# A graph attention layer: a third buffer of gathered rows, edge features in two partition halves, six steps per loop turn

## The chip, the cores and the metric

The kernel runs on one core of one Trainium2 chip. The metric is the device time of one execution in microseconds (us), as the median of several runs. A profile is one further execution, recorded by the hardware profiler; its span runs from the first to the last instruction.

## What is computed

One layer of a graph network over 12500 nodes of 128 features and 400000 edges, sorted by their destination, each with 64 features. The reference, cut to what matters:

```python
h = relu(layernorm(x))                                # 12500 x 128
x_proj = concat([h[src], efeats], axis=1) @ W_proj.T + b   # one row of 128 per edge, 4 heads of 32
e = sum(x_proj * attn_vec, axis=-1)                   # 4 logits per edge
ex = exp(e - segment_max(e, dst)[dst])
alpha = ex / segment_sum(ex, dst)[dst]
h_neigh = segment_sum(x_proj * alpha, dst)
out = x + layernorm(relu((h_neigh + h) @ W_out.T + b_out)) * gamma + beta
```

## The kernel before, in words

A first stage normalizes the nodes and writes a table of 132 columns per node to DRAM: the projected row and its 4 logits. A last stage divides the sums by their denominators, scatters them, and does the output projection. Between them lies the edge stage, which this case is about.

The 400000 edges are 125 **steps** of 25 tiles of 128 edges. A step is worked in nine **chunks** of 3 tiles (the last has one). For step s:

- GpSimd gathers the 25 x 128 table rows by the indices `meta_sb` into a buffer `G`, one indirect DMA per tile (line 403), 25 a step.
- TensorE multiplies the edge features `ef_sb` (64 partitions x 3200) by `we` into PSUM (`edge_part`, line 491), one chunk ahead of its addition.
- VectorE adds that to the gathered rows, chunk by chunk (`add_chunk`, line 711).
- In the next period come the attention's running maxima and weights, a chain between VectorE, TensorE and ScalarE in the positions 0 to 5 (`attention`), then the weighting of the rows (`weight`, line 841), and ScalarE's 0/1 selection matrices (`select`).
- TensorE sums the weighted rows by destination (`sums`, line 539), and VectorE accumulates each tile's sum into `U` at an offset from `boff` (`accumulate`, line 861), which it holds in registers: `offsets` loads 25 of them.

The steps are software-pipelined. A **period** s has nine positions c. In it VectorE adds chunk c of step s; the attention is that of step s-1; the sums and accumulations run six positions late (LAG = 6): at positions 6 to 8 chunks 0 to 2 of step s-1, at positions 0 to 5 chunks 3 to 8 of step s-2. Each engine runs its own program in order. The periods 2 to 121 are a hardware loop of 30 turns of four (UNROLL = 4) on each engine, the others are written out. At the start of a turn VectorE loads the registers of the previous step's offsets once more.

`G`, `meta_sb`, `boff`, `ef_sb` and `seg_sb` have two buffers each, taken by turns. GpSimd's chunk c of step s waits until the sums of chunk c of step s-2 are done. SyncE's queue carries, for each step, the indices (after the additions of step s-2), the edge features (after the edge matmuls of s-2), the offsets (after the accumulations of s-2) and the ids for the cuts (`seg`, after the attention of s-2), in this order; a wait holds all that is behind it:

```python
sp.wait_ge(s_e, (s - 1) * CHUNKS)
sp.dma_start(ef_sb[q], ef[bass.ds(s, 1)]...)
sp.wait_ge(s_acc, (s - 1) * TILES)
sp.dma_start(boff[q][:], boff_dram[bass.ds(s, 1), :])
```

A count of (s - 1) * TILES says that all steps up to s-2 are done, and so for the other semaphores.

Of the kernel before, what the change touches and what calls it, by code (L numbers as in the profile page):

```python
# [22 lines left out]
P = 128  # L23
HEADS = 4
# [13 lines left out]
UNROLL = 4  # L38
# [12 lines left out]
def gnn_layer(nc, x, meta, seg, dq, ef, w_nat, w_t, b_proj, attn, wo_t, b_out, gamma, beta, out):  # L51
# [4 lines left out]
    assert 3 + UNROLL <= NS <= P and NC > GRP  # L56
# [3 lines left out]

    TURNS = (NS - 3) // UNROLL
    LEFT = range(2 + TURNS * UNROLL, NS)

    with ExitStack() as ctx:
# [20 lines left out]
        WK = max(2 * TILES * UW + 2 * SE, 4 * SE + 1, NC * D)  # L85
        work = sb("work", [P, WK])
        G = [work[:, q * TILES * UW:(q + 1) * TILES * UW].rearrange("p (t w) -> p t w", w=UW) for q in range(2)]
        ef_sb = [work[0:ED, 2 * TILES * UW + q * SE:2 * TILES * UW + (q + 1) * SE] for q in range(2)]
        ncrel_all = sb("ncrel_all", [P, TILES, NS])
        boff = [sb(f"boff{q}", [1, TILES], I32) for q in range(2)]  # L90
        meta_sb = [sb(f"meta{q}", [P, 3 * TILES], I32) for q in range(2)]
# [33 lines left out]
        we = sb("we", [ED, TW])  # L125
# [64 lines left out]
        s_meta = [sem(f"s_meta{q}") for q in range(2)]  # L190
        s_seg_in = [sem(f"s_seg_in{q}") for q in range(2)]
        s_off = [sem(f"s_off{q}") for q in range(2)]
        s_ef = [sem(f"s_ef{q}") for q in range(2)]
        s_gat = [[sem(f"s_gat{q}_{c}") for c in range(CHUNKS)] for q in range(2)]
# [60 lines left out]
        WLOADS = 9  # L255
# [32 lines left out]
        def _(sp):  # L288
# [8 lines left out]
            def loads(s, q):  # L297

                peel = isinstance(s, int)
                if not peel or s >= 2:  # L300
                    sp.wait_ge(s_add, (s - 1) * CHUNKS)
                    settle(sp)
                    sp.wait_ge(s_id, (s - 1) * 2)
                settle(sp)
                sp.dma_start(meta_sb[q][:], meta[bass.ds(s, 1)].rearrange("o p m -> (o p) m")).then_inc(s_meta[q], 16)
# [4 lines left out]
                if not peel or s >= 2:  # L310
                    sp.wait_ge(s_acc, (s - 1) * TILES)
                if peel and s == 0:
                    sp.wait_ge(s_boff, 16)
                settle(sp)
                sp.dma_start(boff[q][:], boff_dram[bass.ds(s, 1), :]).then_inc(s_off[q], 16)
# [17 lines left out]
            loads(0, 0)  # L333
            loads(1, 1)

            sp.wait_ge(s_u0, 1)
            sp.dma_start(cols_of(neigh, 0, NC), cols_in(U, 0, NC)).then_inc(s_z, 16)
            with nc.Fori(0, TURNS, engines=(sp.engine,), hint_back_edge=True) as k:
                for j in range(UNROLL):
                    loads(k * UNROLL + 2 + j, j % 2)  # L340
            for s in LEFT:
                loads(s, s % 2)
# [33 lines left out]
        def _(pool):  # L376
# [17 lines left out]
            def gathers(s, q, turn):  # L394

                pool.wait_ge(s_meta[q], (turn + 1) * 16)
                for c in range(CHUNKS):
                    if not isinstance(s, int) or s >= 2:

                        pool.wait_ge(s_agg, (s - 2) * TILES + chunk_tiles(c)[-1] + 1)  # L400
                    settle(pool)
                    for t in chunk_tiles(c):
                        pool.indirect_dma_start(G[q][:, t, 0:TW], None, table,  # L403
                                                bass.IndirectOffsetOnAxis(ap=meta_sb[q][:, t:t + 1], axis=0)
                                                ).then_inc(s_gat[q][c], 16)

            gathers(0, 0, 0)
            gathers(1, 1, 0)
            with nc.Fori(0, TURNS, engines=(pool.engine,), hint_back_edge=True) as k:
                for j in range(UNROLL):  # L410
                    gathers(k * UNROLL + 2 + j, j % 2, k * (UNROLL // 2) + 1 + j // 2)
            for s in LEFT:
                gathers(s, s % 2, s // 2)
# [12 lines left out]
        def _(pe):  # L426
# [4 lines left out]
            pe.matmul(ps[7][0:ED, 4:4 + HEADS], wnat[:, D:D + ED], ablk[:], start=True, stop=True)  # L431
# [50 lines left out]
            def edge_part(s, q, turn, c):  # L482
# [7 lines left out]
                for i, t in enumerate(chunk_tiles(c)):  # L490
                    mm = pe.matmul(bank[:, i * TW:(i + 1) * TW], ef_sb[q][:, t * P:(t + 1) * P], we[:],  # L491
# [35 lines left out]
            def sums(v, cc):  # L527
# [6 lines left out]
                for t in chunk_tiles(cc):  # L534
# [3 lines left out]
                    for b in range(2):  # L538
                        mm = pe.matmul(agg_ps[t % 3][:, b * UW:(b + 1) * UW],  # L539
                                       sel[cc % 3][:, t - cc * CT, b * P:(b + 1) * P],  # L540
                                       G[pe_slot[0]][:, t, :], start=True, stop=True)
                    mm.then_inc(s_agg, 1)

            pe_slot = [0]

            def period(s, q, turn, new=True, att=True, old=True, cur=True, more=True):

                for c in range(CHUNKS):
                    if c < LAG and old:
                        pe_slot[0] = q  # L550
                        sums(s - 2, c + CHUNKS - LAG)
                    if c >= LAG and cur:
                        pe_slot[0] = 1 - q
                        sums(s - 1, c - LAG)
# [8 lines left out]
            period(0, 0, 0, att=False, old=False, cur=False)  # L563
            period(1, 1, 0, old=False)
            with nc.Fori(0, TURNS, engines=(pe.engine,), hint_back_edge=True) as k:
                for j in range(UNROLL):
                    period(k * UNROLL + 2 + j, j % 2, k * (UNROLL // 2) + 1 + j // 2)
            for s in LEFT:
                period(s, s % 2, s // 2, more=s + 1 < NS)
            period(NS, NS % 2, 0, new=False, more=False)  # L570
            period(NS + 1, (NS + 1) % 2, 0, new=False, att=False, cur=False, more=False)
# [26 lines left out]
        def _(dve):  # L598
# [4 lines left out]
            def weight_columns(step):  # L603
# [6 lines left out]
                if step == 1:  # L610
                    dve.wait_ge(s_aw, 1)
                    dve.tensor_copy(wx[:, D:TW], ps[7][:, 0:HEADS]).then_inc(s_wc, 1)
                    dve.tensor_copy(we[:, D:TW], ps[7][0:ED, 4:4 + HEADS]).then_inc(s_wc, 1)
# [91 lines left out]
            def add_chunk(s, q, turn, c):  # L705

                ts = chunk_tiles(c)
                dve.wait_ge(s_gat[q][c], (turn + 1) * 16 * len(ts))
                dve.wait_ge(s_e, s * CHUNKS + c + 1)
                rows = G[q][:, ts[0]:ts[-1] + 1, 0:TW]  # L710
# [4 lines left out]
            def node_ids(s, q):  # L715
# [4 lines left out]
                cur, before = meta_sb[q][:, TILES:2 * TILES], meta_sb[q][:, 2 * TILES:3 * TILES]  # L720
                dve.tensor_tensor(started[:], cur, before, ALU.not_equal).then_inc(s_id, 1)
                if not peel or s >= 2:
                    dve.wait_ge(s_agg, (s - 1) * TILES)
                dve.wait_ge(s_id, 2 * s + 1)
                dve.tensor_tensor(G[q][:, :, UW - 1], started[:], cur, ALU.mult).then_inc(s_id, 1)
# [27 lines left out]
            def attention(u, q, c, part):  # L753
# [47 lines left out]
                if c == 5 and part == 0:  # L801
# [3 lines left out]
                    dve.tensor_copy(G[q][:, :, D:TW],  # L805
# [30 lines left out]
            def weight(q, c):  # L836

                ts = chunk_tiles(c)
                rows = G[q][:, ts[0]:ts[-1] + 1, 0:D].rearrange("p t (h d) -> p t h d", h=HEADS)
# [4 lines left out]
            def offsets(q, turn):  # L844

                dve.wait_ge(s_off[q], (turn + 1) * 16)
                settle(dve)
                return nc.values_load_multi_w_load_instructions(  # L848
                    boff[q][0:1, 0:TILES], engines=[dve.engine], min_val=0,
# [13 lines left out]
            def period(s, q, turn, offs, new=True, att=True, old=True, cur=True):  # L863

                if old and offs is None:
                    offs = offsets(q, turn - 1)
                for c in range(CHUNKS):
# [3 lines left out]
                    if c == LAG and cur:  # L873
                        if isinstance(s, int) and s == 1:
                            dve.wait_ge(s_z, 16)
                        offs = offsets(1 - q, turn - 1 + q)
# [5 lines left out]
                    if att:  # L882
                        attention(s - 1, 1 - q, c, 0)

                    if c + 1 < LAG and old:
                        weight(q, c + 1 + CHUNKS - LAG)
                    if c + 1 >= LAG and cur:
                        weight(1 - q, c + 1 - LAG)
                    if att:
                        attention(s - 1, 1 - q, c, 1)  # L890
                    if len(tiles) > 1:
                        accumulate(v, tiles[1], offs)
                    if att:
                        attention(s - 1, 1 - q, c, 2)
                    if new:
                        add_chunk(s, q, turn, c)
                    if att:
                        attention(s - 1, 1 - q, c, 3)
                    if len(tiles) > 2:
                        accumulate(v, tiles[2], offs)  # L900
                    if att:
                        attention(s - 1, 1 - q, c, 4)
                    if new and c == 5:
                        node_ids(s, q)
# [4 lines left out]
            period(0, 0, 0, None, att=False, old=False, cur=False)  # L909
            period(1, 1, 0, None, old=False)  # L910
            with nc.Fori(0, TURNS, engines=(dve.engine,), hint_back_edge=True) as k:
                for j in range(UNROLL):
                    offs = period(k * UNROLL + 2 + j, j % 2, k * (UNROLL // 2) + 1 + j // 2, offs if j else None)
            for i, s in enumerate(LEFT):
                offs = period(s, s % 2, s // 2, offs if i else None)
            offs = period(NS, NS % 2, NS // 2, offs, new=False)
            period(NS + 1, (NS + 1) % 2, (NS + 1) // 2, offs, new=False, att=False, cur=False)
# [53 lines left out]
        def _(act):  # L971
# [8 lines left out]
            act.dma_start(we[:, 0:D], w_t[D:D + ED, :]).then_inc(s_w, 16)  # L980
# [67 lines left out]
            def attention(u, q, step):  # L1048
                if step == 0:
                    act.wait_ge(s_add, (u + 1) * CHUNKS)  # L1050
                    if not isinstance(u, int) or u >= 1:
                        act.wait_ge(s_lt, u)
                    act.copy(lc[:].rearrange("p (h t) -> p h t", h=HEADS),  # L1053
                             G[q][:, :, D:TW].rearrange("p t h -> p h t")).then_inc(s_lc, 1)
# [9 lines left out]
            def period(s, q, new=True, att=True, old=True, cur=True):  # L1064
                for c in range(CHUNKS):
# [5 lines left out]
                    if att and c in (0, 4, 5):  # L1071
                        attention(s - 1, 1 - q, {0: 0, 4: 2, 5: 3}[c])
# [3 lines left out]
            period(0, 0, att=False, old=False, cur=False)  # L1076
            period(1, 1, old=False)
            with nc.Fori(0, TURNS, engines=(act.engine,), hint_back_edge=True) as k:
                for j in range(UNROLL):
                    period(k * UNROLL + 2 + j, j % 2)  # L1080
            for s in LEFT:
                period(s, s % 2)
            period(NS, NS % 2, new=False)
# [59 lines left out]
```

## Time and profile before

| | us |
|---|---|
| three runs | 4312.2, 4312.49, 4326.35 |
| median | 4312.49 |
| span of the profiled execution | 4329.8 |
| TensorE, VectorE, GpSimd, ScalarE busy in it | 3628.9, 3110.1, 3084.7, 2395.0 |
| first gather starts at | 113.59 |
| last gather starts at | 4099.64 |

The page of the profile lists busy time by engine, then the costliest groups of instructions with their mean time and the idle time ahead of them with what ended it. "Issue" is time in which an engine waited for nothing that the profile shows. PE is TensorE (PEld its weight loads), DVE VectorE, ACT ScalarE, POOL GpSimd, SP SyncE (SPq its queue). The gathers' time on GpSimd is the writing of descriptors; the rows land later. PEclk is the granted share of TensorE's full clock.

### The profile page before, as it was taken

The page shows a single profiled execution, that of the slowest core. Times are in us where ns is not written, and L with a number is a line of the kernel's source. Part 1 is how long each engine was busy: PE and PEld are TensorE (multiplying, and loading weights), DVE is VectorE, ACT ScalarE, POOL GpSimd, SP SyncE. Part 2 cuts the span into 40 slices and gives each one's busy share as a digit, 9 for nine tenths or more (in the row PEclk, how much of TensorE's full clock was granted, in tenths as well). Part 3 has the DMA queues.
Part 4 walks back from the last instruction along what each step waited for, and adds up shares of the span by engine and source line. Part 5 has one row for each costly group of instructions (what it writes and reads, how often), then busy time and mean ns, then how long its engine had stood idle before and what let it go on. Part 6 is the DMA issues. An engine that isn't in the chain of part 4 may idle for free.

```text
span 4329.8 us, 90216 instructions
## 1 busy us (share of the span) xinstructions
PE 3628.9 (84%) x21236; PEld 3160.5 (73%) x21236; DVE 3110.1 (72%) x9489; ACT 2395.0 (55%) x5081; POOL 3084.7 (71%) x3232
## 2 busy tenths in 40 slices
PE   4688888888888888888888888888888888888868
PEld 3577777777777777777777777777777777777757
DVE  6577777777777777777777777777777777777755
ACT  5355555555555555555555556555555555555534
POOL 0777777777777777777777777777777777777655
PEclk9678878877888888878887888888878788788878
DMA  5533333333333333333333333333333333333244
GB/s 134 150 80 88 77 78 86 78 78 86 77 80 85 79 87 81 83 83 78 88 79 80 87 79 87 79 88 79 82 84 79 85 79 78 87 79 85 68 117 122
DMA packets 204876, 374.56 MB, mean 87 GB/s; under 512 B 74705, under 2 KB 138850, under 8 KB 196495
## 3 DMA queue, kind: packets, MB, share of 16 engines
q0 software_dynamic: 103136, 217.81, 20.9%
q1 hardware_dynamic: 100202, 154.02, 14.9%
q14 instruction: 235, 1.93, 0.2%
q10 hardware_dynamic: 1282, 0.46, 0.1%
q8 instruction: 21, 0.34, 0.0%
HBM read 346.20 MB, written 25.88 MB: 86 GB/s over the span
## 4 chain that ended last, share of the span: by engine, by line
PE 46%; issue 15%; DVE 13%; DMA 10%; POOL 10%; DVEq 3%; ACT 1%; POOLq 0%; SPq 0%; ACTq 0%
PE ps L539 29%; PE ps L491 12%; POOL work L403 9%; DMA work<-table_dram,meta 9%; DVE U L861 5%; DVE ext L764 1%; DVE work L841 1%; DVEq L848 1%; DVE work L711 1%; DVEq L861 1%; DVE suf L750 1%; DVE ccomp L777 1%; DVE carry L773 1%; PE ps L525 1%; POOL neigh_dram L420 1%
## 5 line engine op out<-in xcount | busy, mean ns | idle before, releaser
L403 POOL DMA_INDIRECT work<-table_dram,meta x3125 | 2955.9, 946 | 1088.5 <-issue 917.9
L539 PE MATMUL ps<-work,selmem 128*128 128x133 f32 x12500 | 2188.3, 334 | 197.9 <-DVE U L861 98.4
L539 PEld LDWEIGHTS ps<-work,selmem 128*128 128x128 f32 x12500 | 1930.2, 233 | 337.9 <-DVE U L861 252.6
L861 DVE TENSOR_TENSOR U<-U,ps 128x266 f32 x3125 | 1327.4, 425 | 628.2 <-PE ps L539 536.5
L1045 ACT ACTIVATE selmem<-selmem 128x768 f32<-128x768 f32 x1125 | 895.3, 796 | 1302.0 <-PE ps L539 1275.8
L1039 ACT ACTIVATE selmem<-iota,ncrel 128x256 f32<-128x256 f32 x3125 | 1354.6, 493 | 1.3 <-issue 1.3
L491 PE MATMUL ps<-we,work 64*128 64x132 f32 x6250 | 1197.3, 332 | 38.0 <-DVE work L711 26.5
L491 PEld LDWEIGHTS ps<-we,work 64*128 64x128 f32 x6250 | 952.3, 222 | 224.6 <-issue 103.7
L711 DVE TENSOR_TENSOR work<-work,ps 128x396 f32<-128x396 f32 x1125 | 590.3, 525 | 190.4 <-DMA work<-table_dram,meta 186.1
L841 DVE TENSOR_TENSOR work<-work,ps 128x384 f32<-128x384 f32 x1125 | 576.3, 512 | 0.0
L525 PE MATMUL ps<-r,hot 1*128 1x4 f32 x250 | 60.9, 312 | 165.9 <-DVE r L817 163.1
L525 PEld LDWEIGHTS ps<-r,hot 1*128 1x128 f32 x250 | 50.0, 247 | 192.6 <-DVE r L817 189.1
L512 PE MATMUL ps<-ident,ccomp 1*100 1x1 f32 x250 | 28.6, 181 | 192.2 <-DVE ccomp L777 192.2
L827 DVE TENSOR_SCALAR fac<-ps 128x4 f32<-128x4 f32 x125 | 20.3, 162 | 226.7 <-issue 226.7
L512 PEld LDWEIGHTS ps<-ident,ccomp 1*100 1x100 f32 x250 | 21.6, 125 | 213.1 <-issue 213.1
L420 POOL DMA_INDIRECT neigh_dram<-U,rowi x98 | 122.0, 1245 | 75.4 <-DVE U L937 46.1
L1062 ACT ACTIVATE rr<-dr 1x4 f32<-1x4 f32 x125 | 25.5, 204 | 243.9 <-DVE dr L812 188.4
L1059 ACT ACTIVATE pt<-dd 100x128 f32<-100x128 f32 x125 | 38.7, 310 | 172.5 <-DVE dd L794 172.5
L620 DVE BATCH_NORM_STATS2 stats<-selmem 128x6 f32<-128x128 f32 x98 | 21.4, 281 | 84.0 <-ACT selmem L1096 84.0
L582 PE MATMUL ps<-ident,h 128*128 128x128 f32 x196 | 45.4, 320 | 35.0 <-DMA U<-neigh_dram 35.0
L1053 ACT COPY lc<-work 128x100 f32<-128x100 f32 x125 | 45.8, 366 | 47.6 <-DVE work L711 46.4
L764 DVE COPY ext<-ps 1x400 f32<-1x400 f32 x125 | 69.3, 554 | 0.0
(110 smaller groups left out, 1945.6 us busy)
## 6 DMA issues: line engine op xcount, KB each, us to landing
work<-in_ef SPq DMA_DIRECT2D x125, 800.0 KB
work<-table_dram,meta POOLq DMA_INDIRECT x3125
seg<-in_seg SPq DMA_DIRECT2D x125, 50.8 KB
neigh_dram<-U SPq DMA_DIRECT2D x1, 6272.0 KB, 25.4
U<-neigh_dram SPq DMA_DIRECT2D x24, 256.0 KB, 2.9
out_h<-selmem SPq DMA_DIRECT2D x24, 256.0 KB, 2.3
table_dram<-U SPq DMA_DIRECT2D x4, 1320.0 KB, 6.7
meta<-in_meta SPq DMA_DIRECT2D x125, 37.5 KB
```

Of the source, the lines that this page charges most:

```text
L403: pool.indirect_dma_start(G[q][:, t, 0:TW], None, table, bass.IndirectOffsetOnAxis(ap=meta_sb[q][:, t:t + 1], axis=0)).then_inc(s_gat[q][c ...
L420: pool.indirect_dma_start(neigh, bass.IndirectOffsetOnAxis(ap=rowi[:, b:b + 1], axis=0), U[:, b * UW:b * UW + D], None, bounds_check=N - 1 ...
L491: mm = pe.matmul(bank[:, i * TW:(i + 1) * TW], ef_sb[q][:, t * P:(t + 1) * P], we[:], start=True, stop=True)
L512: mm = pe.transpose(sm_ps[0:GH, 400 + i:401 + i], ccomp[0:1, i * GH:(i + 1) * GH], ident[0:1, 0:1])
L525: pe.matmul(sm_ps[:, 404:404 + HEADS], hot[0:1, :], r1[0:1, :], start=True, stop=True).then_inc(s_rf, 1)
L539: mm = pe.matmul(agg_ps[t % 3][:, b * UW:(b + 1) * UW], sel[cc % 3][:, t - cc * CT, b * P:(b + 1) * P], G[pe_slot[0]][:, t, :], start=True ...
L711: dve.tensor_tensor(rows, rows, e_ps[(q * CHUNKS + c) % 2][:, 0:len(ts) * TW].rearrange("p (t w) -> p t w", w=TW), ALU.add).then_inc(s_add, 1)
L764: dve.tensor_copy(ext[0:1, :, :, 1:TILES + 1], sm_ps[0:1, 0:4 * GH].rearrange("o (k h t) -> o k h t", k=4, h=HEADS)).then_inc(s_car, 1)
L841: dve.tensor_tensor(rows, rows, w.unsqueeze(3).to_broadcast([P, len(ts), HEADS, HD]), ALU.mult).then_inc(s_f, 1)
L861: dve.tensor_tensor(two, two, agg_ps[t % 3][:, 0:2 * UW], ALU.add).then_inc(s_acc, 1)
L1039: act.activation(dist[par][:, i, :], iota[:], ACT.Abs, bias=ncrel[q][:, t:t + 1]).then_inc(s_dist, 1)
L1045: act.activation(sel[cc % 3][:, 0:len(ts), :], dist[par][:, 0:len(ts), :], ACT.Relu, bias=1.0, scale=-1.0).then_inc(s_sel, 1)
```

## The change

- `G`, `meta_sb` and `boff` get a third buffer (SLOTS_G = 3), with semaphores of their own. Step s uses buffer s mod 3; the gathers of chunk c wait for the sums of chunk c of step s-3.
- The edge features of even steps lie in partitions 0 to 63 and those of odd steps in partitions 64 to 127 of the same columns; `we` is held twice, in both halves, and the matmuls of a step use the half of its features. One more weight load and one more small matmul at the start fill it.
- SyncE's loads are in another order. The indices are loaded one step earlier in the queue (`load_meta(s + 1)` at the head of `loads(s)`), with the same condition for a step's indices as the third buffer allows: additions and node ids of step s-3. Then come the edge features, the cut ids, and last the offsets, which wait for the accumulations of step s-3.
- The write of the node ids into `G` waits for the sums of step s-3 in place of s-2.
- The loop does six periods per turn (UNROLL = 6, a multiple of 2 and 3) in 20 turns, periods 3 to 122.

The other buffers stay at two, and every arithmetic instruction of a step is as it was. The diff, cut to its core:

```diff
-UNROLL = 4
+UNROLL = 6
+SLOTS_G = 3
+PRE = 3
...
-        WK = max(2 * TILES * UW + 2 * SE, 4 * SE + 1, NC * D)
+        GW = SLOTS_G * TILES * UW
+        WK = max(GW + SE, 4 * SE + 1, NC * D)
...
+        ef_sb = [work[q * ED:(q + 1) * ED, GW:GW + SE] for q in range(2)]
...
-        we = sb("we", [ED, TW])
+        we = sb("we", [2 * ED, TW])
...
+            def load_meta(s, g):
+
+                if not isinstance(s, int) or s >= SLOTS_G:
+                    sp.wait_ge(s_add, (s - 2) * CHUNKS)
+                    settle(sp)
+                    sp.wait_ge(s_id, (s - 2) * 2)
+                settle(sp)
+                sp.dma_start(meta_sb[g][:], meta[bass.ds(s, 1)].rearrange("o p m -> (o p) m")).then_inc(s_meta[g], 16)
+
+            def loads(s, q, g):
 
                 peel = isinstance(s, int)
...
+                if not peel or s + 1 < NS:
+                    load_meta(s + 1, (g + 1) % SLOTS_G)
                 if not peel or s >= 2:
                     sp.wait_ge(s_e, (s - 1) * CHUNKS)
                 settle(sp)
                 sp.dma_start(ef_sb[q], ef[bass.ds(s, 1)].rearrange("o d e -> (o d) e")).then_inc(s_ef[q], 16)
-                if not peel or s >= 2:
-                    sp.wait_ge(s_acc, (s - 1) * TILES)
...
                 sp.dma_start(seg_sb[q][:], seg[bass.ds(s, 1)].rearrange("o r e -> (o r) e")).then_inc(s_seg_in[q], 16)
+                if not peel or s >= SLOTS_G:
+                    sp.wait_ge(s_acc, (s - 2) * TILES)
+                if peel and s == 0:
+                    sp.wait_ge(s_boff, 16)
+                settle(sp)
+                sp.dma_start(boff[g][:], boff_dram[bass.ds(s, 1), :]).then_inc(s_off[g], 16)
...
-            def gathers(s, q, turn):
+            def gathers(s, g, turn):
+                pool.wait_ge(s_meta[g], (turn + 1) * 16)
                 for c in range(CHUNKS):
...
+                    if not isinstance(s, int) or s >= SLOTS_G:
+
+                        pool.wait_ge(s_agg, (s - SLOTS_G) * TILES + chunk_tiles(c)[-1] + 1)
...
-                    mm = pe.matmul(bank[:, i * TW:(i + 1) * TW], ef_sb[q][:, t * P:(t + 1) * P], we[:],
+                    mm = pe.matmul(bank[:, i * TW:(i + 1) * TW], ef_sb[q][:, t * P:(t + 1) * P], we[q * ED:(q + 1) * ED, :],
                                    start=True, stop=True)
```

## Rows read from the trace of the kernel before

**Rows 1.** The page: its head and part 1, busy us, share and instructions

```profile
span 4329.8 us, 90216 instructions
...
PE 3628.9 (84%) x21236; PEld 3160.5 (73%) x21236; DVE 3110.1 (72%) x9489; ACT 2395.0 (55%) x5081; POOL 3084.7 (71%) x3232
```

**Rows 2.** The page, part 5: count, busy us, mean ns, idle before, releaser

```profile
L403 POOL DMA_INDIRECT work<-table_dram,meta x3125 | 2955.9, 946 | 1088.5 <-issue 917.9
L539 PE MATMUL ps<-work,selmem 128*128 128x133 f32 x12500 | 2188.3, 334 | 197.9 <-DVE U L861 98.4
...
L861 DVE TENSOR_TENSOR U<-U,ps 128x266 f32 x3125 | 1327.4, 425 | 628.2 <-PE ps L539 536.5
...
L711 DVE TENSOR_TENSOR work<-work,ps 128x396 f32<-128x396 f32 x1125 | 590.3, 525 | 190.4 <-DMA work<-table_dram,meta 186.1
...
L827 DVE TENSOR_SCALAR fac<-ps 128x4 f32<-128x4 f32 x125 | 20.3, 162 | 226.7 <-issue 226.7
```

**Rows 3.** Timeline of GpSimd, start: start us, us, engine, line, idle before

```profile
113.59 1.16 POOL L403 DMA_INDIRECT work<-table_dram,meta  x1 [57.34 <-issue]
...
145.02 0.94 POOL L403 DMA_INDIRECT work<-table_dram,meta  x1 [0.30 <-issue]
...
207.44 0.94 POOL L403 DMA_INDIRECT work<-table_dram,meta  x1 [0.30 <-issue]
```

**Rows 4.** Timeline at the end of the gathers, GpSimd and VectorE

```profile
4099.64 0.94 POOL L403 DMA_INDIRECT work<-table_dram,meta  x1 [0.30 <-issue]
...
4105.23 0.29 DVE L711 TENSOR_TENSOR work<-work,ps 128x132 f32<-128x132 f32 x1
```

**Rows 5.** Waits, 247 to 4050 us: us in total, times, longest

```profile
POOL work L403 <- issue: 820.0, 2652, 1.2
...
POOL work L403 <- PE ps L539: 160.5, 311, 3.9
...
DVE work L711 <- DMA work<-table_dram,meta: 154.2, 129, 3.6
...
PEld ps L491 <- issue: 85.1, 358, 0.2
```

**Rows 6.** Timeline of VectorE: the first additions of steps 4 and 122

```profile
247.40 0.56 DVE L711 TENSOR_TENSOR work<-work,ps 128x396 f32<-128x396 f32 x1
...
4014.65 0.56 DVE L711 TENSOR_TENSOR work<-work,ps 128x396 f32<-128x396 f32 x1
```

**Rows 7.** Windows, two undisturbed steps: busy by engine, PEclk, DMA share, GB/s

```profile
698.60:731.40 32.80, 30.54 (x158) 26.95 (x158) 23.43 (x71) 16.30 (x35) 21.68 (x23) 0.69 0.31 76
1726.30:1756.20 29.90, 26.08 (x165) 22.99 (x165) 23.05 (x72) 18.18 (x39) 21.44 (x23) 0.86 0.35 83
```

**Rows 8.** Timeline of step 76, around an edge-feature load

```profile
2562.03 0.94 POOL L403 DMA_INDIRECT work<-table_dram,meta  x1 [0.31 <-PE ps L539]
...
2564.64 0.57 DVE L711 TENSOR_TENSOR work<-work,ps 128x396 f32<-128x396 f32 x1 [1.17 <-DMA work<-table_dram,meta]
...
2564.87 0.50 SPq L309 DMA_DIRECT2D work<-in_ef  x1
...
2565.78 0.94 POOL L403 DMA_INDIRECT work<-table_dram,meta  x1 [0.31 <-issue]
...
2572.60 0.57 DVE L711 TENSOR_TENSOR work<-work,ps 128x396 f32<-128x396 f32 x1 [3.13 <-DMA work<-table_dram,meta]
```

**Rows 9.** Windows of 3 us, same columns, ahead of and in the burst

```profile
2559.00:2562.00 3.00, 2.63 (x20) 2.05 (x18) 2.83 (x11) 2.07 (x5) 2.12 (x3) 1.00 0.18 45
...
2568.00:2571.00 3.00, 3.00 (x13) 2.53 (x13) 1.43 (x5) 1.85 (x4) 2.12 (x3) 0.50 0.92 185
```

**Rows 10.** Timeline of VectorE: first accumulation of a turn

```profile
2109.09 0.43 DVE L861 TENSOR_TENSOR U<-U,ps 128x266 f32 x1 [2.68 <-issue]
```

**Rows 11.** DMA queues of instructions, 600 to 3900, then 0 to 600

```profile
q14 instruction: 181, 1.48, 0.2%
...
q8 instruction: 9, 0.15, 0.1%
```

More of the change, by code:

```diff
@@ L55, in gnn_layer @@
     FULL = N // P
-    assert 3 + UNROLL <= NS <= P and NC > GRP
+    assert PRE + UNROLL <= NS <= P and NC > GRP
     NG = -(-NC // GRP)
@@ L430, in _ @@
             pe.matmul(ps[7][:, 0:HEADS], wnat[:, 0:D], ablk[:], start=True, stop=True)
-            pe.matmul(ps[7][0:ED, 4:4 + HEADS], wnat[:, D:D + ED], ablk[:], start=True, stop=True)
+            for i in range(2):
+                pe.matmul(ps[7][i * ED:(i + 1) * ED, 4:4 + HEADS], wnat[:, D:D + ED], ablk[:], start=True, stop=True)
             pe.wait_ge(s_wc, 2)
@@ L540, in sums, with period @@
                                        sel[cc % 3][:, t - cc * CT, b * P:(b + 1) * P],
-                                       G[pe_slot[0]][:, t, :], start=True, stop=True)
+                                       G[g][:, t, :], start=True, stop=True)
                     mm.then_inc(s_agg, 1)
-            pe_slot = [0]
-            def period(s, q, turn, new=True, att=True, old=True, cur=True, more=True):
+            def period(s, q, g, turn, new=True, att=True, old=True, cur=True, more=True):
                 for c in range(CHUNKS):
                     if c < LAG and old:
-                        pe_slot[0] = q
-                        sums(s - 2, c + CHUNKS - LAG)
+                        sums(s - 2, (g - 2) % SLOTS_G, c + CHUNKS - LAG)
                     if c >= LAG and cur:
-                        pe_slot[0] = 1 - q
-                        sums(s - 1, c - LAG)
+                        sums(s - 1, (g - 1) % SLOTS_G, c - LAG)
                     if new and c + 1 < CHUNKS:
@@ L751, in scan, with attention @@
                                            ALU.add, ALU.max).then_inc(chain, 1)
-            def attention(u, q, c, part):
+            def attention(u, q, g, c, part):
                 later = not isinstance(u, int) or u >= 1
@@ L842, in weight, with offsets @@
                                   ALU.mult).then_inc(s_f, 1)
-            def offsets(q, turn):
-                dve.wait_ge(s_off[q], (turn + 1) * 16)
+            def offsets(g, fill):
+                dve.wait_ge(s_off[g], (fill + 1) * 16)
                 settle(dve)
                 return nc.values_load_multi_w_load_instructions(
-                    boff[q][0:1, 0:TILES], engines=[dve.engine], min_val=0,
+                    boff[g][0:1, 0:TILES], engines=[dve.engine], min_val=0,
                     max_val=(BLK - 1) * UW,
@@ L875, in period @@
                             dve.wait_ge(s_z, 16)
-                        offs = offsets(1 - q, turn - 1 + q)
+                        offs = offsets(g1, fill - (g < 1))
                         rescale(s - 1, offs[0])
@@ L1046, in select, with attention @@
                                bias=1.0, scale=-1.0).then_inc(s_sel, 1)
-            def attention(u, q, step):
+            def attention(u, g, step):
                 if step == 0:
```

152 lines of the change are left out of this document (73 added, 79 removed).

## The prediction

> **What bounds the kernel now.** I read the page first, for its busy shares: TensorE 84%, the others 55 to 72% [rows 1]. No engine is full, so the bound is a ring of waits or an engine whose time between instructions isn't counted. The page's costliest groups name it: GpSimd's gathers, 3125 of 946 ns with 1088.5 us idle before them, nearly all put down to "issue" [rows 2]. Next I read GpSimd's timeline. At the start, where nothing holds it, the gathers at 145.02 and 207.44 us are 50 apart: one per 1.248 us, 0.94 of work and 0.30 of issue [rows 3]. A step has 25 gathers, so GpSimd alone can't do a step faster than 31.2 us. From the first gather to the last it took 4099.64 - 113.59 = 3986.05 us for 3124 intervals [rows 3, 4], against 3124 x 1.2484 = 3900.0 at the free pace. GpSimd is thus 98% of the way to its own bound, and **86.0 us is all that another buffer can win in the gather phase**.
>
> Third, the waits between 247 and 4050 us [rows 5]. Both ends wait for each other: GpSimd for TensorE's sums (160.5 us over 311 gathers; 0.30 of each is the issue time it pays anyway, so 160.5 - 93.3 = 67 us), VectorE's additions for a gather's DMA (154.2 us). GpSimd's own issue idle is 820.0 - 2652 x 0.30 = 24 us above the free pace. 67 + 24 = 91 agrees with the 86.
>
> That pair of waits is what too few buffers look like. The gather of chunk c of step s waits for the sums of chunk c of step s-2. By TensorE's order (LAG = 6 of 9 chunks) those come at position c-3 of step s, three chunks before the addition that wants the new rows. So a slow stretch of TensorE stops GpSimd, and the lateness comes back to VectorE. The steps do vary: two without any wait on a gather took 32.80 us at a granted clock of 0.69 and 29.90 us at 0.86 (a mix of the two levels, 1.2 and 2.4 GHz) [rows 7].
>
> **How fast is the rest without gathers?** The additions that open steps 4 and 122 are 4014.65 - 247.40 = 3767.25 us apart over 118 steps: 31.93 us each [rows 6]. VectorE's waits for gathers are 154.2 / 118 = 1.31 us of that [rows 5]. If all comes back, the engines' own step is 30.62 us; if none does, 31.93. GpSimd needs 31.2. I take a value near 30.7. VectorE runs its instructions in order, and the accumulations and weightings behind a blocked addition are what TensorE's sums wait for, so little of the wait is hidden. Against it: the mean of the two undisturbed steps is 31.35. But lateness is what spares a step the wait, so slow steps are over-represented among them. GpSimd stays the bound if over 0.73 of the 1.31 us comes back.
>
> **The change, part by part.**
> Third buffer of rows, indices and offsets. A gather now needs the sums of step s-3, which come at position c-3 of step s-1: it may run 12 chunks (some 42 us) ahead of its addition in place of 3 chunks (some 10.6 us). The largest swing seen between two undisturbed steps is 2.9 us [rows 7], so GpSimd should hardly ever be held: the 67 us go. Of the 24 us of extra issue idle, waits for the index load are part, and that load now goes out a step earlier; I let half stay, +12 us, bounds 0 and 24.
>
> The loads on SyncE's queue. The index load of step s+1 goes ahead of the edge features of s; the offsets, whose wait for the accumulations of step s-2 held the whole queue to the fifth chunk of the step, go last and wait for s-3. Behind that wait stood the cut ids, the next indices and the 800 KB of edge features. So now the feature load leaves at the end of the step before, some five chunks earlier. It matters because it is a burst: features issued at 2564.87, DMA share 0.92 in 2568 to 2571 against 0.18 ahead of it [rows 8, 9]. The last gather of a chunk issued at 2562.03 was added at 2564.64, 1.7 us after its end (2562.97); that of the next chunk, issued at 2565.78 and done at 2566.72, at 2572.60, 5.9 us after [rows 8]. The burst doesn't slow GpSimd, only the landing. After the change it falls on chunks 0 to 2. A gather that is well ahead hides 4.2 us more of landing; one at GpSimd's heels doesn't, and VectorE then trails GpSimd by that amount, once, as a constant and not per step, since GpSimd doesn't wait for it. Cost between 0 and 5 us, at the end; I take 0. If the cover is gone, that is, if GpSimd had to wait, each step would pay up to 4.2.
>
> Six steps per turn. A turn's first step loads the 25 offsets once more: VectorE idles 2.68 us at the accumulation of 2109.09 [rows 10]; the regular load of offsets costs 226.7 / 125 = 1.81 [rows 2]. 20 turns for 30 save 10 x 1.81 = 18 us of VectorE, or 0.15 us a step: 30.5 in place of 30.6. On the path only if the engines bound; with GpSimd as the bound it is worth 0. The bodies grow by half, which is a rival below.
>
> Edge features in partitions 64 to 127 on odd steps, weights loaded twice. Same count and shape of matmuls. No row shows matmuls in the upper half; the nearest is the 0.24 us of idle ahead of an edge group's weight load now (85.1 us over 358 groups [rows 5]). Bounds: 0, and one more such idle per group, 9 x 0.24 = 2.2 us a step on TensorE; nothing below 0, as all groups of a step use one half. I take 0, as the switch between 64 and 128 rows is there either way. The Trainium skill (TensorEngine Tiling (Array Packing), Key Properties) says that changing the tiling mode drains the engine and changing only the tile doesn't, which no row here can separate; it would make this 0 too.
>
> One more small load and two small matmuls at the start: an entry of SyncE's queue takes 0.50 us [rows 8], so +0.5 for one of ScalarE's, bounds 0 and 1. The looser wait of the node ids (sums of s-3) removes nothing: the last of the sums it waited for is accumulated at the head of the same position.
>
> **Sum.** First gather 113.6 + 0.5; gathers 3900.0 + 12; from the last gather to the end 4329.8 - 4099.64 = 230.2, unchanged [rows 1, 4]. Together 4256.3 us, 73.5 less than the profiled 4329.8. The profiled execution is 17.3 above the median of 4312.49 (one of the three runs is 4326.35); I take the difference off the median: **4239 us**. The bounds of the costs give 4239 - 12 - 0.5 - 3 (the last addition comes 5.6 us after the last gather starts [rows 4]; 0.94 + 1.7 = 2.6 would do) = 4223, and 4239 + 12 + 0.5 + 5 = 4257.
>
> **Rivals.**
> A, GpSimd bounds (above): 4239, own range 4223 to 4257. For it: 31.2 lies above 30.6. Chance 0.58.
> B, the engines bound. Less than 0.73 us of the wait comes back, and a step takes 31.35 to 31.75: TensorE's or the attention's chain was nearly as late as the gathers. 4312 - 124 x (31.93 - step) is 4240 to 4290, and 4265 at 31.55. For it: the slow step of 32.80 had no gather wait at all [rows 7]. Then VectorE's waits for gathers vanish and GpSimd's for sums stay. Chance 0.22.
> C, nothing to measure: the waits only change their name, or SyncE's order holds the indices back so that the third buffer isn't filled ahead; 4291 to 4334. Against it: the index load of step s+1 waits only for additions of step s-2. Chance 0.08.
> D, slower, by the clock. Place: chunks 2 to 7 of a step, where TensorE waits for the attention's chain. At the low level for that stretch a step is 32.80 in place of 29.90 [rows 7]. The feature burst now falls on the chunks just ahead of it, and an addition that is late there leaves TensorE with less to do. The price is 2.9 us for each step that turns slow; it decides from the point where the engines' mean step passes 31.93 + 0.17, that is (32.1 - 29.9) / 2.9 = 76% of the steps slow; at 90%, 32.5 x 125: 4312 + 71 = 4383. Chance 0.07.
> E, code loading. The trace shows 181 packets on instruction queue 14 between 600 and 3900 us, about 7 per turn of four steps, and none on queue 8, which had 9 before that [rows 11]: one engine's body is loaded again every turn, another's isn't. The engine of the larger body (TensorE, 12500 / 125 = 100 matmuls recorded a step at line 539 alone, and as many weight loads [rows 2]) may start to be reloaded with six steps in it. Price by the nearest row: VectorE's turn start beyond the offsets, 2.68 - 1.81 = 0.87 us [rows 2, 10], if TensorE's clock falls with it one slow step, 2.9: 3.8 us a turn, 0.63 a step, 31.1: still under 31.2, and no cost. At twice that a step is 30.5 + 1.26 = 31.75: 4290. Chance 0.05.
> By the Trainium skill (Runtime: NRT & Kernel Launch, Instruction fetch mechanics), TensorE's instruction memory holds 2048 instructions and a taken branch to a target outside the window stalls; that is the rule that speaks against six steps.
>
> **Chances and range.** Within 0.5% (21.6 us) is about what a measurement can't tell from no change. A, B and E give faster, 0.85, of which 0.03 go to "same" for B's upper edge: 0.82; same 0.03 + 0.08 = 0.11; slower 0.07. A and B hold 0.80, so the range is 4223 to 4291.
>
> **What the profile after would show.** Right: gathers 1.25 us apart nearly throughout, from first to last 3900 to 3925 us; GpSimd's waits for sums near nothing; VectorE's for gathers still there or larger, moved to where the burst then falls. Step time 31.2 to 31.4. Wrong: GpSimd still held by sums (B), a mean clock well below 0.81 (D), packets on queue 8 in the loop and idle at turn starts (E), or a last addition far behind the last gather.

## The result and the profile after

| | before | after |
|---|---|---|
| median, us (4 runs each) | 4319.42 | 4252.69 |
| lowest to highest | 4312.2 to 4328.75 | 4249.28 to 4255.73 |
| span of the profiled execution | 4329.8 | 4247.5 |
| mean granted clock in it | 0.814 | 0.822 |

The ratio is 0.9849, 95% interval [0.9822, 0.9877]: 1.5% faster. The forecast was 4239, its range 4223 to 4291.

The page of the kernel after: its head, parts 1 and 3 (the two instruction queues), and from part 5 the groups that answer to [rows 2].

```profile
span 4247.5 us, 89801 instructions
...
PE 3566.4 (84%) x21238; PEld 3121.8 (73%) x21238; DVE 3095.2 (73%) x9489; ACT 2396.7 (56%) x5081; POOL 3079.0 (72%) x3232
...
q8 instruction: 215, 3.52, 0.4%
q14 instruction: 305, 2.49, 0.2%
...
L414 POOL DMA_INDIRECT work<-table_dram,meta x3125 | 2954.7, 946 | 1009.3 <-issue 902.7
L552 PE MATMUL ps<-work,selmem 128*128 128x133 f32 x12500 | 2138.9, 330 | 202.5 <-DVE U L871 102.6
...
L871 DVE TENSOR_TENSOR U<-U,ps 128x266 f32 x3125 | 1326.2, 424 | 614.9 <-PE ps L552 507.4
...
L721 DVE TENSOR_TENSOR work<-work,ps 128x396 f32<-128x396 f32 x1125 | 589.9, 524 | 129.2 <-DMA work<-table_dram,meta 127.5
...
L837 DVE TENSOR_SCALAR fac<-ps 128x4 f32<-128x4 f32 x125 | 20.2, 162 | 225.8 <-issue 225.8
```

Every engine's own work is what it was: 946 ns a gather, 424 ns an accumulation, 524 ns an addition. The edge-feature matmuls that now use partitions 64 to 127 in every second step average 330 ns (332 before). What moved is idle time: GpSimd's ahead of the gathers went from 1088.5 to 1009.3 us.

The waits of the kernel after, from 247 to 3980 us (us in total, times, longest), against [rows 5]:

```profile
POOL work L414 <- issue: 806.4, 2646, 0.3
...
POOL work L414 <- PE ps L552: 103.9, 341, 0.3
...
DVE work L721 <- DMA work<-table_dram,meta: 98.8, 69, 5.3
```

The longest wait of GpSimd is 0.3 us, which is the issue time of every gather. It is held by nothing, over 2987 gathers. The timeline shows the ends of its run, and the first additions of steps 4 and 122 with the last of all, against [rows 3, 4, 6]:

```profile
113.50 1.16 POOL L414 DMA_INDIRECT work<-table_dram,meta  x1 [57.29 <-issue]
...
251.15 0.56 DVE L721 TENSOR_TENSOR work<-work,ps 128x396 f32<-128x396 f32 x1
...
3933.36 0.56 DVE L721 TENSOR_TENSOR work<-work,ps 128x396 f32<-128x396 f32 x1
...
4019.29 0.94 POOL L414 DMA_INDIRECT work<-table_dram,meta  x1 [0.30 <-issue]
...
4026.96 0.28 DVE L721 TENSOR_TENSOR work<-work,ps 128x132 f32<-128x132 f32 x1
```

The gathers take 4019.29 - 113.50 = 3905.8 us in place of 3986.05, and the free pace gives 3900.0. A step takes (3933.36 - 251.15) / 118 = 31.21 us in place of 31.93: 25 gathers of 1.248 us. **GpSimd is the bound, to 6 us in 3900.**

VectorE still waits 98.8 us for gathers. The timeline of step 64 shows where, and the windows around it the DMA share (last column but one), against [rows 8, 9]:

```profile
2120.17 0.94 POOL L414 DMA_INDIRECT work<-table_dram,meta  x1 [0.31 <-issue]
2120.27 0.49 SPq L318 DMA_DIRECT2D work<-in_ef  x1
...
2121.21 0.56 DVE L721 TENSOR_TENSOR work<-work,ps 128x396 f32<-128x396 f32 x1
...
2127.16 0.57 DVE L721 TENSOR_TENSOR work<-work,ps 128x396 f32<-128x396 f32 x1 [2.77 <-DMA work<-table_dram,meta]
...
2115.00:2118.00 3.00, 1.97 (x15) 1.65 (x14) 2.77 (x8) 2.04 (x4) 2.22 (x3) 1.00 0.20 45
...
2121.00:2124.00 3.00, 3.00 (x25) 2.73 (x24) 2.58 (x8) 2.56 (x5) 2.09 (x4) 1.00 0.91 210
2124.00:2127.00 3.00, 1.67 (x14) 1.23 (x12) 0.40 (x2) 0.65 (x2) 2.39 (x3) 1.00 0.87 184
```

The edge features (L318) now leave at chunk 0 of the step, the burst follows, and the last gather of chunk 1, done at 2121.11, is added at 2127.16, 6.0 us later. Before, that happened at chunk 6. It costs VectorE 2.77 us here and the kernel nothing, as GpSimd doesn't wait for it.

### The profile page after: what moved, and what is told of

It reads as the page before. It is cut to its first block and busy times, and to the rows that moved or that the text cites. A ratio compares the mean times of both kernels' runs of the same rounds, so it can differ in the third digit from the quotient of the medians.

```text
span 4247.5 us, 89801 instructions
## 1 busy us (share of the span) xinstructions
PE 3566.4 (84%) x21238; PEld 3121.8 (73%) x21238; DVE 3095.2 (73%) x9489; ACT 2396.7 (56%) x5081; POOL 3079.0 (72%) x3232
## 5 line engine op out<-in xcount | busy, mean ns | idle before, releaser
L414 POOL DMA_INDIRECT work<-table_dram,meta x3125 | 2954.7, 946 | 1009.3 <-issue 902.7
L552 PE MATMUL ps<-work,selmem 128*128 128x133 f32 x12500 | 2138.9, 330 | 202.5 <-DVE U L871 102.6
L552 PEld LDWEIGHTS ps<-work,selmem 128*128 128x128 f32 x12500 | 1899.6, 230 | 321.1 <-DVE U L871 251.0
L1051 ACT ACTIVATE selmem<-iota,ncrel 128x256 f32<-128x256 f32 x3125 | 1354.9, 493 | 38.8 <-issue 38.8
```

What stands on the lines that cost most here:

```text
L414: pool.indirect_dma_start(G[g][:, t, 0:TW], None, table, bass.IndirectOffsetOnAxis(ap=meta_sb[g][:, t:t + 1], axis=0)).then_inc(s_gat[g][c ...
L552: mm = pe.matmul(agg_ps[t % 3][:, b * UW:(b + 1) * UW], sel[cc % 3][:, t - cc * CT, b * P:(b + 1) * P], G[g][:, t, :], start=True, stop=True)
L1051: act.activation(dist[par][:, i, :], iota[:], ACT.Abs, bias=ncrel[q][:, t:t + 1]).then_inc(s_dist, 1)
```

## The experiments

"Before" is the kernel before, on the same chip and in the same rounds. The waits shown are those from 247 us to shortly before the last gather. Experiments 6 to 10 are one execution each; 19 executions of the kernel before, beside experiments 3 to 5, spread over 40 us (4297.33 to 4337.46).

**1. Is it the lead?** The changed kernel, with the gathers waiting for step s-2 again:

```diff
-                    if not isinstance(s, int) or s >= SLOTS_G:
+                    if not isinstance(s, int) or s >= 2:
...
-                        pool.wait_ge(s_agg, (s - SLOTS_G) * TILES + chunk_tiles(c)[-1] + 1)
+                        pool.wait_ge(s_agg, (s - 2) * TILES + chunk_tiles(c)[-1] + 1)
```

> The changed kernel with one thing taken back: GpSimd's chunk c of step s waits for the sums of step s-2 again, though three buffers are there. All else (load order, six steps a turn, partition halves) stays. Theory 1, the gain is the longer lead of the gathers: GpSimd is held by sums again and the time goes back to about 4310 us (4295 to 4325), with some 60 us of GpSimd's waits for sums. Theory 2, the gain comes from the new load order (the feature burst no longer falls on late gathers) or from fewer turn starts: the time stays near 4253 (4245 to 4275).

Measured: 4444.05 us, 1.0321 of before [1.0287, 1.0356]. Without the lead the gain is gone, and more than that: I had expected 4310, and the rest of the change makes the kernel 3.2% slower than it was. The waits in this run, and the timeline of step 65:

```profile
POOL work L414 <- PE ps L552: 265.0, 344, 3.8
...
DVE work L721 <- DMA work<-table_dram,meta: 215.7, 107, 4.4
...
2246.29 0.48 SPq L318 DMA_DIRECT2D work<-in_ef  x1
...
2247.20 0.94 POOL L414 DMA_INDIRECT work<-table_dram,meta  x1 [0.30 <-PE ps L552]
2247.42 0.56 DVE L721 TENSOR_TENSOR work<-work,ps 128x396 f32<-128x396 f32 x1
...
2254.76 0.57 DVE L721 TENSOR_TENSOR work<-work,ps 128x396 f32<-128x396 f32 x1 [4.15 <-DMA work<-table_dram,meta]
```

The burst leaves at 2246.29, the last gather of chunk 1 is issued at 2247.20, right into it, and the addition of chunk 1 comes 7.3 us after that of chunk 0. GpSimd's waits for sums are 265.0 - 344 x 0.30 = 162 us, against 67 before [rows 5].

**2. Is it the load order?** The changed kernel with the offsets' load back ahead of the cut ids:

```diff
+                if not peel or s >= 2:
+                    sp.wait_ge(s_acc, (s - 1) * TILES)
...
+                sp.dma_start(boff[g][:], boff_dram[bass.ds(s, 1), :]).then_inc(s_off[g], 16)
                 if not peel or s >= 2:
                     sp.wait_ge(s_r, (s - 1) * 5)
...
-                if not peel or s >= SLOTS_G:
-                    sp.wait_ge(s_acc, (s - 2) * TILES)
```

> The changed kernel with the old place and wait of the offsets' load: after the edge features and ahead of the cut ids, waiting for the accumulations of step s-2, so that SyncE's queue is held to the middle of the step as before. Theory 1 (lead alone): gathers 1.25 us apart throughout, time 4250 to 4262; VectorE's waits for gathers go back from chunks 1 and 2 to chunks 5 to 8. Theory 2 (the order matters): 4270 to 4310.

Measured: 4260.16 us, 0.9880 [0.9859, 0.9901]; the changed kernel has 0.9849 [0.9822, 0.9877]. The intervals overlap, so the order is worth between nothing and some 0.7%. With three buffers GpSimd keeps its pace wherever the burst falls (longest wait 0.3 us):

```profile
POOL work L414 <- issue: 812.0, 2663, 0.3
...
DVE work L721 <- DMA work<-table_dram,meta: 140.2, 107, 4.0
```

**3. Both taken back**, edits 1 and 2 together; six steps a turn, the partition halves and the doubled weights are left of the change.

> The changed kernel with both taken back: the gathers wait for the sums of step s-2, and the offsets' load stands again ahead of the cut ids and holds the queue. What is left of the change is six steps a turn, the two partition halves and the extra weight load. Theory O (in the run with the short lead and the new order, 4444 us, the feature burst fell on gathers that had just been issued, 196 us of waits at chunk 1): the burst is back at chunks 5 to 8 and the time returns to 4305 to 4330. Theory K (the 120 us come from code loading by TensorE and ScalarE with six steps a turn, or from the upper partition half): 4400 to 4440.

Measured: 4321.03 us, 1.0015 [0.9998, 1.0032]. That is theory O's range: the 120 us between 4444 and 4321 go with the place of the burst, and experiment 10 shows that they need the burst. What is left of the change (six steps, partition halves, doubled weights) is together worth nothing; a gain of one of them that hides a loss of another isn't excluded.

**4. Six steps a turn alone**, in the kernel before:

```diff
-UNROLL = 4
+UNROLL = 6
```

> The kernel before with six steps a turn and nothing else. Theory K: the larger bodies of TensorE and ScalarE are loaded again every turn and cost, 4330 or more. Theory O: ten turn starts less are worth 0 to 20 us, the loading of code costs about as little: 4295 to 4325.

Measured: 4338.75 us against 4314.94, 1.0049 [1.0026, 1.0072]. That is in theory K's range, though its size is small: half a per cent lost in place of a small gain. Instruction queues between 600 and 3900 us, against [rows 11]:

```profile
q8 instruction: 173, 2.83, 0.4%
q14 instruction: 172, 1.41, 0.2%
```

Queue 8, silent with four steps, carries 173 packets of 16 KB, 10 per turn. And TensorE idles at the turn starts, some 2 us ahead of a turn's first addition, where the kernel before has no such wait of TensorE (247 to 4050 us):

```profile
PE ps L539 <- issue: 47.4, 19, 3.6
```

That is 2.5 us each, and the likely loss; no run takes it away by itself. In experiment 3 queue 8 has 173 packets as well, but TensorE has no such idle time, and no loss shows. What decides whether it waits stays open.

**5. Twelve steps a turn** in the changed kernel:

```diff
-UNROLL = 6
+UNROLL = 12
```

> The changed kernel with twelve steps a turn, 10 turns in place of 20. If GpSimd alone bounds, turn starts of the other engines are covered: 4248 to 4256, no difference. If turn starts (2.0 to 2.7 us of VectorE and ScalarE each) are on the path: 20 to 30 us less, 4225 to 4235. If code loading costs in proportion to the body: slower, over 4260.

Measured: 4253.02 us, 0.9856 [0.9823, 0.9889]: no difference. Turn starts and code loading are covered once GpSimd bounds.

**6. One more gather a step** in the changed kernel:

```diff
...
+                    if c == 8:
+                        pool.indirect_dma_start((spare0, bias, wnat)[g][:, 0:TW], None, table,
+                                                bass.IndirectOffsetOnAxis(ap=meta_sb[g][:, 24:25], axis=0)
+                                                ).then_inc(s_gat[g][c], 16)
...
-                dve.wait_ge(s_gat[g][c], (fill + 1) * 16 * len(ts))
+                dve.wait_ge(s_gat[g][c], (fill + 1) * 16 * (2 if c == 8 else len(ts)))
```

> The changed kernel with one more gather a step (tile 24 a second time, into a tile that nobody reads), 26 in place of 25. Theory A (GpSimd bounds): + 125 x 1.25 = 156 us, 4405 to 4412. Theory B (the engines bound, GpSimd has slack): under + 60 us, since 32.5 us a step would be slack against bounds other than GpSimd only in part.

Measured: 4418.2 us, 165.5 above the 4252.69 of the changed kernel, or 1.32 us per added gather: a little above its 1.25, on the side of theory A by far. The time follows the number of gathers.

**7. Four gathers less a step**, in the changed kernel:

```diff
+                    if c >= 7 and (not isinstance(s, int) or s >= SLOTS_G):
+                        continue
                     for t in chunk_tiles(c):
...
-                dve.wait_ge(s_gat[g][c], (fill + 1) * 16 * len(ts))
+                dve.wait_ge(s_gat[g][c], (fill + 1) * 16 * len(ts) if c < 7 else 16 * len(ts))
```

> The changed kernel without the gathers of chunks 7 and 8 (4 of 25 tiles) from step 3 on: those chunks add to old rows, the other work is all there. GpSimd then needs 21 x 1.25 = 26.2 us a step. Theory A (GpSimd bounds, the engines' own step is 30.5 to 30.7): the step falls to that, 0.6 to 0.8 us less than 31.25, so 4253 - 122 x 0.7 = 4165 (4155 to 4180). Theory B (the engines bound as well, own step 31.2): 4240 to 4253.

Measured: 4045.97 us, lower than both expectations. The first additions of steps 4 and 122, and who waits now:

```profile
245.51 0.56 DVE L723 TENSOR_TENSOR work<-work,ps 128x396 f32<-128x396 f32 x1
...
3733.20 0.56 DVE L723 TENSOR_TENSOR work<-work,ps 128x396 f32<-128x396 f32 x1
...
POOL work L416 <- PE ps L554: 486.0, 400, 6.3
```

A step takes (3733.20 - 245.51) / 118 = 29.56 us. GpSimd waits for sums up to 6.3 us, VectorE for no gather at all (no such row is left). **The engines' own step is 29.56 us**, at a mean clock of 0.856, and not 30.6.

**8. The same four gathers less, in the kernel before:**

```diff
+                    if c >= 7 and (not isinstance(s, int) or s >= 2):
+                        continue
...
-                dve.wait_ge(s_gat[q][c], (turn + 1) * 16 * len(ts))
+                dve.wait_ge(s_gat[q][c], (turn + 1) * 16 * len(ts) if c < 7 else 16 * len(ts))
```

> The kernel before without the gathers of chunks 7 and 8 (4 of 25 tiles) from step 2 on; those chunks add to old rows. It measures the engines' own step with two buffers. If the change made the engines' work neither dearer nor cheaper, the step is 29.6 to 29.9, as the 29.56 of the same cut in the changed kernel, and the time 4040 to 4085. If the partition halves or the code loading cost the engines something, this is faster than that: under 4040. If two buffers still couple with 21 gathers a step: over 4090.

Measured: 4251.65 us, the last of the three cases. With two buffers four gathers less win 63 us (4315 - 4252), with three they win 207 (4253 - 4046):

```profile
POOL work L405 <- PE ps L541: 687.3, 403, 6.5
...
DVE work L713 <- DMA work<-table_dram,meta: 168.7, 91, 3.7
```

GpSimd's waits for sums are 687.3 - 403 x 0.30 = 566 us, so it isn't short of pace, and yet VectorE waits 168.7 us for its rows, more than before (154.2 [rows 5]). Something delays rows that are issued just in time. The next pair asks, with all 25 gathers, whether that is the burst.

**9, 10. No feature loads from step 2 on**, in the kernel before and in the kernel of experiment 1:

```diff
-                sp.dma_start(ef_sb[q], ef[bass.ds(s, 1)].rearrange("o d e -> (o d) e")).then_inc(s_ef[q], 16)
+                if peel and s < 2:
+                    sp.dma_start(ef_sb[q], ef[bass.ds(s, 1)].rearrange("o d e -> (o d) e")).then_inc(s_ef[q], 16)
...
-                    pe.wait_ge(s_ef[q], (turn + 1) * 16)
+                    pe.wait_ge(s_ef[q], 16)
```

> The kernel before without the edge-feature loads from step 2 on (the features of steps 0 and 1 are used over and over; all other work is there, so the result is another). Two buffers, no burst. Theory O (the feature burst makes gathers land late, and two buffers have no lead to cover it): VectorE's waits at chunks 5 to 7 go, GpSimd runs at its pace, 4245 to 4265. Theory S (slow stretches of TensorE stop GpSimd, whatever the burst, as the prediction had it): GpSimd is still held by sums, 4290 to 4320.

> The kernel of 4444 us (changed, but with the gathers waiting for the sums of step s-2 again), without the edge-feature loads from step 2 on. Theory O: the 196 us of waits at chunk 1 go, and the time falls to 4245 to 4270. Theory S: something else in the new order couples the engines, and at least half of the 190 us above the changed kernel stays: over 4345.

Measured: 4259.08 and 4256.46 us (before, beside them: 4320.31). Both fall to GpSimd's pace, on a lead of three chunks. The waits of the first, and the window of one of its slow steps:

```profile
POOL work L404 <- issue: 836.7, 2743, 0.6
...
DVE work L712 <- DMA work<-table_dram,meta: 141.3, 192, 1.5
...
POOL work L404 <- PE ps L540: 72.0, 234, 1.0
...
2372.30:2406.40 34.10, 31.06 (x163) 27.20 (x162) 23.81 (x71) 17.95 (x39) 25.87 (x28) 0.70 0.26 58
```

GpSimd's waits for sums are 72.0 - 234 x 0.30 = 1.8 us, where they were 67 [rows 5], and the longest wait of VectorE is 1.5 us. In total VectorE waits hardly less, 141.3 us against 154.2, where I had expected those of chunks 5 to 7 to go: it now follows GpSimd's pace in short waits, most of them at chunk 5. Slow steps are still there, as the one of 34.1 us at a granted clock of 0.70 (from first addition to first addition, 30 of the 118 steps take over 33 us, where the kernel before has 39), and GpSimd never waits over 1.0 us. Nor is it the clock: it is 0.837 in experiment 9, but 0.825 in experiment 10, beside 0.822 in the kernel after, and the times are the same. Theory S falls as it stands: slow stretches by themselves don't stop GpSimd. It takes the burst, which makes rows late, and with them VectorE, the sums and the gathers of the step after next.

Slow steps may still have their part in it. In the trace of the kernel before, GpSimd is held for over 0.5 us in 42 of 118 steps, and the steps ahead of these have a mean granted clock of 0.78, those ahead of the others 0.84. Whether the burst would hold GpSimd without any slow step was not tried.

**11, 12. The burst cut in three, with two buffers**, in the kernel before, beside the changed kernel once more:

```diff
...
-                sp.dma_start(ef_sb[q], ef[bass.ds(s, 1)].rearrange("o d e -> (o d) e")).then_inc(s_ef[q], 16)
+                for k, e0, e1 in ((0, 0, 9), (1, 9, 18), (2, 18, 25)):
+                    if k and (not peel or s >= 2):
+                        sp.wait_ge(s_add, s * CHUNKS + (0, 0, 3)[k])
+                        settle(sp)
+                    sp.dma_start(ef_sb[q][:, e0 * P:e1 * P],
+                                 ef[bass.ds(s, 1), :, e0 * P:e1 * P].rearrange("o d e -> (o d) e")).then_inc(s_ef[q][k], 16)
...
-                if c == 0:
-                    pe.wait_ge(s_ef[q], (turn + 1) * 16)
+                if c in (0, 3, 6):
+                    pe.wait_ge(s_ef[q][c // 3], (turn + 1) * 16)
```

> The kernel before with one change: the edge features of a step are loaded in three pieces (tiles 0 to 8, 9 to 17, 18 to 24), the second once the additions of the step before are done, the third at the third chunk of the step itself. Two buffers, four steps a turn. If the length of the burst is what hurt, a third of it delays a gather by some 1.4 us in place of 4.2, and most of the gain comes without a third buffer: 4255 to 4275. If any burst in the way of a just-issued gather costs nearly the whole delay, or TensorE now waits for a piece: 4300 or more.

> The changed kernel, unedited, on the same chip and in the same rounds as the kernel with the split load: 4247 to 4256. It is the yardstick; if the split load on two buffers beats it, the third buffer buys nothing.

Measured: 4259.52 us, 0.9856 [0.9824, 0.9888], and 4256.28, 0.9852 [0.9821, 0.9883]. The split load on two buffers gives what the whole change gives. Its waits, and three windows of one step, one in each piece of the load:

```profile
POOL work L408 <- issue: 844.7, 2762, 1.1
...
DVE work L716 <- DMA work<-table_dram,meta: 128.6, 212, 1.4
...
POOL work L408 <- PE ps L544: 64.4, 204, 1.1
...
2000.00:2003.00 3.00, 3.00 (x26) 2.75 (x25) 2.53 (x7) 2.83 (x6) 2.10 (x3) 1.00 0.58 143
2009.00:2012.00 3.00, 3.00 (x25) 2.75 (x25) 2.41 (x7) 0.84 (x1) 2.09 (x4) 1.00 0.44 122
2018.00:2021.00 3.00, 3.00 (x13) 2.98 (x14) 1.02 (x6) 2.22 (x6) 2.21 (x3) 0.50 0.61 158
```

No window of 3 us there is over a DMA share of 0.61, where the single load reached 0.92 [rows 9]. VectorE's longest wait for a gather is 1.4 us in place of 3.6. The pieces leave ahead of the additions of chunks 0, 3 and 6, so the load is spread as well as cut. One of them leaves where the whole load left in experiment 1, another where it left in the kernel before, and neither holds GpSimd for long. No version here that does all 25 gathers beats both: each that frees GpSimd ends on the same 3900 us of gathers.

## Why the prediction was right, and where it was not

**The bound and the size of the gain: right.** 3900.0 us at the free pace and nothing left to hold GpSimd; 3905.8 measured, where the sum had 3912, half of 24 us of extra issue idle. Only 6 of it stayed. Tail 228.2 for 230.2; the start came 0.1 us earlier in place of 0.5 later. As a span the sum was 4256.3 and the trace has 4247.5.

**From the profiled execution to the median: mis-sized.** I took 73.5 us off the median, 4239; measured 4252.69. The span of the profiled execution before lay 10 us above the median (4329.8 against 4319.42 of four runs; 17.3 against the three shown), that after 5 below (4247.5 against 4252.69); some 2 us of this are that a run's time is that much longer than its span. A difference of spans (82.3) isn't one of medians (66.7), and the kernel before spread over 16 us, the one after over 6.

**Why GpSimd was held: this step failed.** "So a slow stretch of TensorE stops GpSimd, and the lateness comes back to VectorE." Experiment 9 keeps the two buffers and still has slow steps, only the burst is gone, and GpSimd's waits for sums fall from 67 us to 1.8. The rows of the burst were read, and its 4.2 us were priced, but only as what the change might move, not as what held the kernel before. VectorE's waits sat at the burst, which was the sign. The forecast stood all the same, as it took the gain from the distance to GpSimd's free pace, and that is reached by whatever ends the holds.

**The engines' own step: the size was off.** 30.62 by subtracting VectorE's waits, 29.56 measured. The clock may be part of it, 0.856 against 0.814 in the trace that the 30.62 came from, and so may the DMA traffic of four gathers that are gone; neither was tried apart. Rival B, which needed over 31.2, was further off than the 0.22 it got.

**The new load order.** "Cost between 0 and 5 us, at the end", with the cover of the third buffer: borne out, the waits moved to chunks 0 to 2 as said. "If the cover is gone [...] each step would pay up to 4.2": experiment 1 pays (4444 - 4253) / 125 = 1.5.

**The parts costed at nothing.** The partition halves: right by the row that priced them, the idle time ahead of an edge group's weight load, 0.24 us as before, and experiment 3 shows no cost of them and six steps together:

```profile
PEld ps L504 <- issue: 82.1, 344, 0.2
```

Turn starts worth 0 with GpSimd as the bound: right by experiment 5, though in the kernel before six steps lose 0.5% where I had them gain 18 us.

**Rivals.** C and D didn't come. E's reload did: between 600 and 3900 us queue 8 has 176 packets, where it had none [rows 11]. It is hidden behind the gathers, as priced: GpSimd's longest wait is 0.3 us. The idle time isn't always at the engine that E named. TensorE's shows in experiment 4 alone among the kernels with six steps. In the kernel after it is ScalarE that idles at turn starts, 38.8 us over 19 turns, and queue 14 has more packets there than in experiment 4 (172), where ScalarE doesn't idle so:

```profile
q8 instruction: 176, 2.88, 0.4%
q14 instruction: 245, 2.01, 0.2%
...
ACT selmem L1051 <- issue: 38.8, 19, 2.4
```

By the Trainium skill (Runtime: NRT & Kernel Launch, Instruction fetch mechanics), TensorE's instruction memory takes 2048 instructions and is refilled in blocks of 16 KB; the packets of queue 8 are of that size (2.88 MB / 176) and appear with the longer body, so the trace agrees. By the same section a taken branch out of the window stalls until its target is fetched. TensorE's 2.5 us at each turn start of experiment 4 fit that; no run here shows why the kernel after, with the same packets, has none of it.

## What to carry to other kernels

Where a small, latency-bound transfer is issued just in time, look at what else is on the DMA engines when it is late, before buying a buffer for it: cutting one 800 KB load in three did the same for this kernel as a third buffer. When two edits come together, ask of each what it costs without the other: the new load order is harmless with the third buffer and costs 2.8% (4444 against 4321) without it. And once an instruction stream's free pace times its count is the whole time, only fewer or cheaper instructions help: leaving out four gathers of 25 was worth 5% here.

## What the runs showed of the hardware

- A load of 800 KB on SyncE's queue delays the landing of a gather that GpSimd issues into it: 1.7 us after its end without the load [rows 8], 6 us with it, at a DMA share of 0.9 (one gather read in each case). The gathers' own 0.94 us and 0.30 of issue don't change.
- With three buffers the place of the burst moves the time by at most some 0.7% (experiment 2), with two it costs far more at chunk 1 than at chunks 5 to 8: 4444 us against 4321 (experiments 1 and 3). Why the place makes so much of a difference, with the attention's chain starting at chunk 1, was not taken apart.
- With six steps a turn and nothing else changed, TensorE idles 2.5 us at each turn start, and queue 8 carries 10 packets of 16 KB a turn (experiment 4). The same packets come without that idle time in the kernel after.
- The mean granted clock of the profiled executions doesn't follow the time: 0.814 in the kernel before and 0.822 after, 0.837 and 0.825 without feature loads (experiments 9 and 10), 0.827 with six steps alone, which is slower than before, 0.856 with 21 gathers a step, 0.804 with 26.
